# Patches and second attention in another order on the queues; last turn of the first attention and routing of its last six tiles reordered

**Profiler page.** How to read it: one execution, slowest core, us unless ns; L and a number is a source line. 1 busy time by engine, 2 the same in 40 slices (tenths; PEclk the granted TensorE clock), 3 DMA queues, 4 the chain that set the end, 5 groups by cost and what they waited for, 6 DMA issues and landing times.

```text
span 1227.2 us, 22643 instructions
## 1 busy us (share of the span) xinstructions
PE 1030.3 (84%) x7328; PEld 818.8 (67%) x7328; DVE 667.8 (54%) x1579; ACT 424.2 (35%) x884; POOL 328.2 (27%) x238
## 2 busy tenths in 40 slices
PE   5489979887279999999999995897889898685765
PEld 4368867776268888888888884554566565464643
DVE  0366636776734444444444443895656666554555
ACT  0245555663012222221212221454544545353314
POOL 0000000221542632543606002704333433312104
PEclk8799989998589999999999998998887989796977
DMA  6401144321265323144220001531101101020243
GB/s 239 149 38 48 51 141 151 98 95 40 86 169 185 119 64 142 45 145 147 65 95 27 31 22 57 172 110 45 28 26 34 30 26 28 21 78 27 63 164 113
DMA packets 68699, 104.84 MB, mean 85 GB/s; under 512 B 15141, under 2 KB 53637, under 8 KB 66285
## 3 DMA queue, kind: packets, MB, share of 16 engines
q1 hardware_dynamic: 44941, 52.13, 13.9%
q0 software_dynamic: 5904, 34.61, 7.9%
q10 hardware_dynamic: 17776, 17.04, 4.1%
HBM read 74.60 MB, written 30.41 MB: 86 GB/s over the span
## 4 chain that ended last, share of the span: by engine, by line
PE 66%; DVE 15%; issue 6%; ACT 4%; DMA 4%; ACTq 1%; POOL 1%; DVEq 0%; SPq 0%; POOLq 0%
PE psum L1733 19%; PE psum L1748 10%; PE psum L1589 6%; PE psum L1821 4%; PE psum L1741 3%; PE psum L1846 2%; PE psum L1653 2%; DMA work<-in_patches 2%; PE psum L1874 2%; PE psum L1859 2%; PE psum L1556 1%; ACTq L840 1%; PE psum L1884 1%; PE psum L1957 1%; PE psum L1899 1%
## 5 line engine op out<-in xcount | busy, mean ns | idle before, releaser
L1235 DVE TENSOR_TENSOR work<-work,psum 128x512 f32<-128x512 f32 x86 | 59.1, 688 | 218.4 <-ACT work L724 218.4
L1733 PE MATMUL psum<-w_high,xT_high 128*128 x344 | 139.4, 405 | 1.1 <-DVE xT_low L1229 1.1
L1733 PE MATMUL psum<-w_low,xT_high 128*128 x344 | 135.2, 393 | 0.0
L1733 PE MATMUL psum<-w_high,xT_low 128*128 x344 | 134.7, 391 | 0.0
L724 ACT ACTIVATE work<-psum 128x512 f32<-128x512 f32 x86 | 51.6, 600 | 206.8 <-PE psum L1733 206.8
L1748 PE MATMUL psum<-w_high,hidT_high 128*128 x344 | 103.6, 301 | 0.6 <-DVE hidT_low L1242 0.6
L1748 PE MATMUL psum<-w_high,hidT_low 128*128 x344 | 96.0, 279 | 0.0
L1748 PE MATMUL psum<-w_low,hidT_high 128*128 x344 | 96.0, 279 | 0.0
L522 POOL TENSOR_TENSOR w_low<-big,w_high 128x6144 fp32r<-128x6144 f32 x7 | 94.2, 13463 | 0.6
L520 POOL CAST w_high<-big 128x6144 fp32r<-128x6144 f32 x7 | 37.3, 5324 | 187.9 <-PE psum L1748 177.0
L1733 PEld LDWEIGHTS psum<-w_low,xT_high 128*128 128x128 f32 x344 | 64.8, 188 | 14.8
(11 more groups left out here) (293 smaller groups left out, 2288.9 us busy)
## 6 DMA issues: line engine op xcount, KB each, us to landing
big<-in_w_gu POOLq DMA_DIRECT2D x7, 2048.0 KB, 8.9
work<-v_scratch SPq DMA_DIRECT2D x32, 256.0 KB
big<-in_w_down POOLq DMA_DIRECT2D x7, 1024.0 KB, 11.5
work<-slot_in_scratch SPq DMA_DIRECT2D x43, 128.0 KB, 2.1
slot_out_scratch<-work ACTq DMA_DIRECT2D x43, 128.0 KB, 1.7
v_scratch<-work SPq DMA_DIRECT2D x18, 256.0 KB, 2.0
work<-in_rope SPq DMA_DIRECT2D x18, 192.0 KB, 2.4
work<-in_patches SPq DMA_DIRECT2D x8, 384.0 KB, 4.4
```

Of the source, the lines that this page charges most:

```text
L1235: nc.vector.tensor_tensor(hid[:, s, :], sil[:, s, :], psum[:, 2 * s + 1, :], ALU.mult).then_inc(S("hid_ready"), 1)
L1733: m = nc.tensor.matmul(psum[:, 2 * half + a, :], f32r(x_[:, s, k, :]), f32r(w_[:, ds(at + k * 2 * F + a * F + half * 512, 512)]), start=(k ...
```

**Starting point.**

- median of 3 runs: 1230.02 us (1228.55 to 1238.34)
- profiled execution: 1229.3 us, span 1227.2 us
- mean granted clock of PE: 0.909 of 2.4 GHz
- busy: PE: 1030.3 us (84%)
- busy: DVE, ACT, POOL: 667.8, 424.2, 328.2 us
- DMA: 104.84 MB

**Reference program.**

```python
h = tok(x, Wp, b)                    # 64 patches of 768 numbers an image, one matmul, + position table
h = concatenate([h, txt], axis=1)    # 16 images x 141 rows x 256
h = h + attn0(layernorm(h))          # 8 heads of 64; q and k normalised; exp(16 q.k - 16)
h = h + ffn0(layernorm(h))           # 8 experts, the best 2 of softmax(x w_gate); silu(g) * u, down
h = h + attn1(layernorm(h))          # rope; 16 heads of 16; softmax(q.k / 4)
h = h + ffn1(layernorm(h))           # each of 16 heads picks one image at each place; attention over the places; layernorm
return h
```

**Modification.** Three places are rewritten; the work is the same except where the counts of instructions are given.

- **Front.** The loop becomes a list. Four loads of two tiles' patches each (786 KB) go to four places at once, behind `w_tok`. Of the row vectors one of five is loaded at first, the others behind the first group of h and counted with it. Stores of tiles go on SP's queue, not ACT's. SP loads group 0 of h after tile 3, group 1 after tile 6, group 2 at the end. ACT's queue loads the text in two parts (6 and 10 images), and constants and weights ahead of the second part. DVE adds tiles 0 to 4, normalises group 0, adds tiles 5 to 7 and then makes the low halves of the weights; PE waits for these at its first projection.
- **Last turn of the first attention and the last six tiles.** In turn 15 PE stops after the values; ACT makes the last reciprocal ahead of a copy; DVE clips ahead of `norm2`. The o0 products of the last four tiles go to four banks. `choose` and `give_slots` run three times for two tiles each, where they ran for two and then four. The pad table is made first of the tables and has a signal of its own, for which SP's pad stores wait; SP waits for the tables behind them. The first expert's low halves are made ahead of the gates.
- **Second attention.** `scores_rest` goes ahead of `select1` on PE, `keep_vT` ahead of the third exponent on ACT.

```diff
-        pt = view(work, 0, 2, PK, P)
-        posb = view(work, 1536, D)
-        h0s = view(work, 1792, 2, D)
+        pt_places = (view(work, 0, 2, PK, P), *(view(work, 4912 + 1536 * n, 2, PK, P) for n in range(3)))
+        posb = view(wexp, 6400, D)
+        h0s = view(wexp, 6656, 2, D)
...
         @block.sync
-            with sp.Fori(0, IMAGES // 4) as i:
+            sp.dma_start(wtok_sb, w_tok).then_inc(S("pt_ld0"), 16)
+            for n in range(IMAGES // 4):
+                sp.dma_start(pt_places[n].rearrange("p o k n -> p o (k n)"), patches[2 * n:2 * n + 2, :, :, :].rearrange("o p k n -> p o (k n)")).then_inc(S(f"pt_ld{n}"), 16)
+                if n == 0:
+                    sp.dma_start(posb, pos_table).then_inc(S("tables_ld"), 16)
+                    sp.dma_start(rowv[:, 0, :], row_vectors[:, 0, :]).then_inc(S("tables_ld"), 16)
+
+            def load_group(g, tiles):
                 for s in range(2):
...
-            sp.wait_ge(S("h0_st"), 32)
-            for s in range(2):
-                sp.wait_ge(S(f"tok_st{s}"), 32 * (IMAGES // 4 + 1))
-            for g in range(GROUPS):
+                    sp.wait_ge(S(f"tok_st{s}"), 32 * ((tiles + 1 - s) // 2))
                 sp.dma_start(h[:, g * GT:(g + 1) * GT, :], h0_d[g * GT * P:(g + 1) * GT * P, :].rearrange("(t p) d -> p t d", p=P)).then_inc(S(f"h_ld{g}"), 16)
+
+            for t in range(IMAGES // 2):
+                sp.wait_ge(S("tok_ready"), t + 1)
+                for r in range(2):
+                    sp.dma_start(h0_img[2 * t + r, 0:PATCHES, :], h0s[64 * r:64 * r + 64, t % 2, :]).then_inc(S(f"tok_st{t % 2}"), 16)
+                if t == 3:
+                    sp.wait_ge(S("h0_st"), 16)
+                    load_group(0, 3)
+                    sp.dma_start(rowv[:, 1:5, :], row_vectors[:, 1:5, :]).then_inc(S("h_ld0"), 16)
+                if t == 6:
+                    sp.wait_ge(S("h0_st"), 48)
+                    load_group(1, 6)
+            load_group(2, IMAGES // 2)
...
-            sp.wait_ge(S("dve_did"), DID["tables_ready"])
+            sp.wait_ge(S("dve_did"), DID["pads_ready"])
             for e in range(EXPERTS):
...
             sp.wait_ge(S("zero_st"), 16 * (EXPERTS + 1))
+            sp.wait_ge(S("dve_did"), DID["tables_ready"])
...
         @block.scalar
-            act.wait_ge(S("pt_ld1"), 16)
-            act.dma_start(h0_img[:, PATCHES:SEQ, :], txt).then_inc(S("h0_st"), 16)
+            act.wait_ge(S("pt_ld0"), 32)
+            act.dma_start(h0_img[0:GT, PATCHES:SEQ, :], txt[0:GT, :, :]).then_inc(S("h0_st"), 16)
+            act.dma_start(const[:, :], constants).then_inc(S("w0_ld"), 16)
+            act.dma_start(wqkv_sb, w_qkv0).then_inc(S("w0_ld"), 16)
+            act.wait_ge(S("h0_st"), 16)
+            act.dma_start(h0_img[GT:IMAGES, PATCHES:SEQ, :], txt[GT:IMAGES, :, :]).then_inc(S("h0_st"), 16)
...
                 keep_vs0(b)
+                if b == IMAGES - 1:
+                    first_reciprocal(b)
                 if b >= 3 and b % 2:
                     keep_x2T(b - 3, 1)
-                first_reciprocal(b)
+                if b < IMAGES - 1:
+                    first_reciprocal(b)
...
-                exp1(b, s, 2)
                 if not first:
                     keep_vT(b)
+                exp1(b, s, 2)
...
         @block.vector
+            def keep_tok(t):
+                dve.wait_ge(S("tok_ps"), t + 1)
+                if t >= 2:
+                    dve.wait_ge(S(f"tok_st{t % 2}"), 32 * (t // 2))
+                nc.vector.tensor_tensor(h0s[:, t % 2, :], psum[:, t % 4, 0:D], posb, ALU.add).then_inc(S("tok_ready"), 1)
+
+            for t in range(5):
+                keep_tok(t)
...
-                dve.wait_ge(S(f"h_ld{g}"), 16)
+                dve.wait_ge(S(f"h_ld{g}"), 16 if g else 32)
...
+            for t in range(5, IMAGES // 2):
+                keep_tok(t)
+            dve.wait_ge(S("act_did"), W0_HIGH)
+            step(nc.vector.tensor_tensor(f32r(w0low), wqkv_sb, w0high, ALU.subtract))
+            dve.sem_inc(S("dve_did"), 1)
...
-                if b >= 3 and not even:
+                if b >= 3 and not even and b + 1 < IMAGES:
                     norm2(b - 3)
...
+            norm2(T12)
             dve.wait_ge(S("ao0_ready"), IMAGES - 1)
             divide0(IMAGES - 1)
...
+            dve.wait_ge(S("gate_ps"), T12 + 2)
+            step(keep_logits(T12, 2, 6, 0))
+            choose(T12)
             norm2(T16)
...
+            dve.wait_ge(S("gate_ps"), T14 + 2)
+            step(keep_logits(T14, 2, 0, 0))
+            choose(T14)
+            dve.wait_ge(S("gate_ps"), T16 + 2)
+            step(keep_logits(T16, 2, 3, 0))
+            choose(T16)
+            dve.wait_ge(S("rank_ps"), T14 + 2)
+            step(place_rank(2, 1, 0))
+            give_slots(T14)
+            dve.wait_ge(S("rank_ps"), T16 + 2)
+            step(place_rank(2, 0, 0))
+            give_slots(T16)
...
+            step(nc.vector.tensor_tensor(pad_tab[:, :], psum[0:1, 7, 0:EXPERTS], region[0:1, :], ALU.add))
+            dve.sem_inc(S("dve_did"), 1)
...
+            dve.wait_ge(S("s0_ps"), 2 * IMAGES)
+            for n in range(3):
+                dve.wait_ge(S("split"), n + 1)
+                w = slice(2048 * n, 2048 * n + 2048)
+                m = nc.vector.tensor_tensor(f32r(wlow[:, EXPW:][:, w]), wraw0[:, w], whigh[:, EXPW:][:, w], ALU.subtract)
+            m.then_inc(S("wexp_ready"), 1)
             step(nc.vector.tensor_tensor(gmix, top2[:, :, 1], top2[:, :, 0], ALU.subtract))
...
         @block.tensor
+            for t in range(IMAGES // 2):
+                if t % 2 == 0:
+                    pe.wait_ge(S(f"pt_ld{t // 2}"), 32 if t == 0 else 16)
+                if t >= 4:
+                    pe.wait_ge(S("tok_ready"), t - 3)
...
+                if first:
+                    pe.wait_ge(S("dve_did"), DID["w0low_ready"])
...
+            o0_tile(T14, 2)
+            pe.wait_ge(S("bank_read"), IMAGES - 2)
+            rank_tiles(T10, 2, 0)
+            o0_tile(T14 + 1, 3)
+            x2T_pair(T12, 1)
             pe.wait_ge(S("vs0_kept"), IMAGES)
-            o0_tile(T16 + 1, 4)
+            gate_pair(T12, 6, 0)
+            o0_tile(T16, 4)
+            o0_tile(T16 + 1, 5)
             x2T_pair(T14, 1)
-            pe.wait_ge(S("bank_read"), IMAGES - 1)
-            gate_pair(T14, 0)
-            x2T_pair(T16, 5)
-            gate_pair(T16, 0, D + 16)
-            pe.wait_ge(S("bank_read"), IMAGES)
+            gate_pair(T14, 0, 0)
             rank_tiles(T12, 2, 2, 0)
-            rank_tiles(T14, 4, 6, 0)
+            x2T_pair(T16, 7)
+            gate_pair(T16, 3, 0)
+            rank_tiles(T14, 2, 1, 0)
+            rank_tiles(T16, 2, 0, 0)
...
             def image1(b, s, turn, first=False, last=False):
...
                 transpose1(b, s, 1, first)
+                scores_rest(b, s)
                 if not first:
                     pe.wait_ge(S("wT_ready"), 6 * b + 3)
                     select1(b - 1, 1 - s)
-                scores_rest(b, s)
```

More of the change, by code:

```diff
@@ L344, in fusion_kernel @@
             "w0low_ready",
+            "pads_ready",
             "tables_ready",
@@ L364, in _ @@
         def _(sp):
-            sp.dma_start(wtok_sb, w_tok).then_inc(S("tables_ld"), 16)
-            sp.dma_start(posb, pos_table).then_inc(S("tables_ld"), 16)
-            sp.dma_start(rowv[:, :, :], row_vectors).then_inc(S("tables_ld"), 16)
-            with sp.Fori(0, IMAGES // 4) as i:
-                for s in range(2):
-                    t = 2 * i + s
-                    sp.wait_ge(S("tok_ps"), t + 1)
-                    sp.dma_start(pt[:, s, :, :], patches[ds(t, 1), :, :, :].rearrange("o p k n -> p (o k) n")).then_inc(S(f"pt_ld{s}"), 16)
@@ L974, in normed @@
                 return nc.vector.tensor_scalar(out_, h[:, t, :], mv[:, t, 0:1], rstd[:, ds(t, 1)], ALU.subtract, ALU.mult)
-            dve.wait_ge(S("tables_ld"), 48)
+            dve.wait_ge(S("tables_ld"), 32)
             step(nc.vector.tensor_tensor(posb, posb, rowv[:, 0, :], ALU.add))
-            dve.sem_inc(S("tok_ready"), 2)
-            with dve.Fori(0, IMAGES // 4) as i:
-                for s in range(2):
-                    t = 2 * i + s
-                    dve.wait_ge(S("tok_ps"), t + 3)
-                    dve.wait_ge(S(f"tok_st{s}"), 32 * (i + 1))
-                    nc.vector.tensor_tensor(h0s[:, s, :], psum[:, s, 0:D], posb, ALU.add).then_inc(S("tok_ready"), 1)
-            for s in range(2):
-                dve.wait_ge(S(f"tok_st{s}"), 32 * (IMAGES // 4 + 1))
-            dve.wait_ge(S("act_did"), W0_HIGH)
-            step(nc.vector.tensor_tensor(f32r(w0low), wqkv_sb, w0high, ALU.subtract))
-            dve.sem_inc(S("dve_did"), 1)
+            def keep_tok(t):
[5 more added lines that the diff above has]
+                keep_tok(t)
             def norm_group(g):
-                dve.wait_ge(S(f"h_ld{g}"), 16)
+                dve.wait_ge(S(f"h_ld{g}"), 16 if g else 32)
```

(25 more changed lines are left out.)

51 lines of the change are left out of this document (14 added, 37 removed).

**Predicted.** The prediction took PE to bound the kernel (66% of the chain). Gains of 17 (front), 10.5 (routing) and 16 (second attention) sum to 43.5 us, taking the 1227.2 span to 1183.7 and the time to 1186 us; range 1170 to 1202.

**Outcome.** Change in run time: -3.8%.

The median fell from 1231.72 us to 1185.44 (1182.93 to 1187.59, four executions each), a ratio of 0.962 with a 95% interval of 0.957 to 0.966. The profiled execution has a span of 1181.1 us, 46.1 less than before, and PE's mean granted clock rose from 0.909 to 0.93. The prediction said 1186. It hit the sum, and two of its three terms were wrong by 5 and 10 us in opposite directions, so that it came out so near is luck.

| | before | after | sooner |
|---|---|---|---|
| first projection, PE | 57.33 | 45.46 | 11.9 |
| division of image 0, DVE (second step) | 180.62 | 169.58 | 11.0 |
| first expert matmul, PE | 346.43 | 326.02 | 20.4 |
| first select1 of the loop, PE | 863.27 | 844.08 | 19.2 |
| last select1, PE | 1068.66 | 1022.99 | 45.7 |

A forecast was written before the change was run, and what follows sets the result against it.

The forecast's parts named there:

- the three stretches: Front, routing and second attention: the chain leaves PE there, and the change edits all three.
- A: Front: patch loads no longer wait for tiles, nor everything for the last store; first projection 17 us sooner, range 13 to 20.
- The worse bound: Front: a store lands only when what is queued ahead is out; first projection at 41.5, gain 15.8 us.
- Rival 3: Front: first group of h late, stores and h behind all loads on one queue; gain 8, time 1195 us; chance 0.05.
- B: First attention's last turn and routing: first low half of the expert's input 10.5 us sooner, DVE last; bounds 8 and 12.
- C: Second attention: shorter chain, 12.3 us an image at full clock, 13.2 at low; 16 us won, bounds 5 and 31.
- Rival 1: Second attention: PE is the bound, POOL does not hold the chain; time 1177 or 1171 us; chance 0.18.
- Rival 2: Second attention: chain keeps its length, select1 bound by the stores anyway; gain 5, time 1197 us; chance 0.12.
- Rival 4: Second attention: PE's clock at the lower level in every image, 18 us an image, time 1258 us; chance 0.015.
- Rival 5: All three edited stretches: no change, each of them would have to be hidden; chance 0.015.

The follow-up runs named there:

- stores_pool: Changed kernel with the eight tile stores on POOL's queue instead of SP's behind the patch loads; 1187.5 us, one execution.
- rowv_late: Changed kernel with the four row vectors loaded behind the third group of h and counted with it; 1186.1 us, one execution.
- best: Changed kernel with all edits the runs pointed to, among them stores on POOL's queue, eight tile places, folded rest-row division, later POOL bias; 1159.6 us, ratio 0.940.
- c_alone: Kernel before with only the second attention's edits (scores_rest ahead of select1, keep_vT ahead of the third exponent); 1208.0 us, ratio 0.981.
- c_pe_alone: Kernel before with only PE's edit of the second attention, scores_rest ahead of select1; 1219.3 us, ratio 0.989.
- b_alone: Kernel before with only the edits of the first attention's last turn and the routing; 1227.3 us, ratio 0.996.
- a_alone: Kernel before with only the front's edits (patches, tile stores, first group of h in the new order); 1221.0 us, ratio 0.989.
- key_halves: Changed kernel with POOL laying out an image's keys in four instructions of half the size instead of two; 1184.8 us, one execution.
- one_input: Changed kernel with DVE's last division of the rest rows folded into the masked product before it, which reads PSUM; 1175.9 us, ratio 0.955.

**Why the prediction was right, and where it was not.**

- **What bounds the kernel, and the three stretches:** right. The three edits gave the whole gain, and what lies between moved as a block: the experts end 20.0 sooner, where they began 20.4 sooner.
- **A, 17 forecast, 11.9 measured, outside its 13 to 20.** The step that failed is the landing of the first store. The worse bound had the queue empty at 20.4, the store of tile 0 landed near 21 and that of tile 2 near 24. The loads kept to it (19.1 on SP's queue, 21.2 on ACT's), but the stores landed at 24.4 and 27.5. The bound gave the first store 0.6 us behind the loads; it took 3.2 behind the later of them, and the 2.6 of a store alone had been left out. The second store took 3.1 behind the first, as forecast. stores_pool shows 4.8 of the first wait as the price of SP's queue; by what mechanism, with the queue's loads landed at 19.1, stays open. The next step, h and row vectors, took 6.0 for 5.2; rowv_late shows the row vectors as the one that ended last. From the statistics to the first projection 11.9 passed; the bounds hold 12.3, though the steps named there (6 to 7.2, 3.37, 0.8) make 10.2 to 11.4. PE began at 7.02, where 8.02 less 1.9 is 6.1 and the prediction has 6.6; it did not matter, since PE was not last. Rival 3, priced at a gain of 8, had the store late as it was, but for loads that no longer stood ahead of it.
- The rule of the Trainium skill, "DMA: Bandwidth & Descriptors", section "Queues, rings and completion order", that on each DMA engine one queue's descriptors are consumed in order and queues take turns, had spoken against the stores' new place. The runs agree with its direction: 11.4 on SP's queue, 6.6 on POOL's. The order within one queue does not account for the last 5.3 of the 11.4, when no load was left on SP's. The 15.8 that I worked out by it was still too good.
- **B, 10.5 forecast, 9.4 measured, inside its bounds.** The step that failed is small: the list of DVE was priced 1.4 too short. The division of image 15 came 2.8 sooner to its stage (2.6 forecast). From there to the slots of tiles 12 and 13 DVE took 13.9, as forecast. The last two chooses and ranks up to the pad table took 0.9 longer, from the tables to the low half it was 0.5. DVE was last, as said; in best, where its list is shorter, the low half waits 0.48 for ACT's copy.
- **C, 16 forecast, 26.5 measured, inside its 5 to 31.** The end gave 2.0, as forecast. The mis-sized term is the period, 162.6 forecast for thirteen and 152.2 measured. The step was the choice of 12.3 between two bounds: the division getting in between POOL's instructions (12.0), or behind its last (12.55). What happens is the first. The division ends at S+9.23 (864.91 from a select1 at 855.68) where I had S+9.5, and 2.5 later select1 starts: 11.7. That is 0.6 in ten images, 5.9. The other 4.5 are the three images that I had left at a lower clock. I had also taken the other ten of before as being at full clock, and seven of them were at 0.87. In after, c_alone and the six further runs on the changed kernel none of the thirteen images is below 1.00; in c_pe_alone, at 12.5 an image, four are, in b_alone six, in a_alone nine. So the full clock goes with the shorter image. That the smaller idle time of PE is what kept it up is argued, not shown.
- The rule of the Trainium skill, "SBUF — State Buffer", section "Who interferes with whom", that the shared port is held for one instruction, is the one that key_halves bears out: the division's time followed the length of POOL's single instruction (0.84 to 1.02 under pieces of 1.40, 0.3 to 0.65 under pieces of 0.77). By it C would have been 20, nearer than my 16. I had rated it as one bound of two because no row of before showed such a hand-over.
- **Rival 1** (PE the bound) was not the case, though after is close to it: 11.7 against the 11.1 of one_input. **Rivals 2, 4 and 5** are out: keep_vT's exponent alone is worth 0.8 an image, and the clock rose.
- **The sum** was right by errors that cancel: A -5.1, B -1.1, C +10.4, 2.0 lost between the stages that the sum did not hold, 0.4 won behind the last select1. From 43.5 that makes 46.1. The range did its work; the terms' own bounds failed in A. One slip in the chances: rivals 2 and 3 together (A 8, C 5) would still make some 23 us, nearly 2%, and not fall within 1%.

**What to carry to other kernels.**

Price a chain that goes round once an image by its links, and look in it for DVE products and scalings that work from SBUF to SBUF while POOL computes: they last to the end of POOL's instruction under way. The cure that paid most here (some 9 us by the two ratios, 0.962 and 0.955) was to fold it into a neighbour that reads PSUM, and the next was to place POOL's one long instruction where no such DVE instruction follows (the last gap fell from 12.97 to 7.23; 2.7 of this is PE's work, at a clock of 1.00 for 0.67). A store that others wait for was better off on another queue than on that of the bulk loads, but moving it alone won 1.7 us in the front and nothing in the whole; in best every tile has a place of its own, so that no tile waits for a store.

**What the runs showed of the hardware.**

- A DVE instruction of 104x32 or even 104x2 numbers can take 4 to 7.7 us under POOL: the two-operand product L1372 7.63 (0.19 alone), the scaling L1355 4.08 and 6.63 (0.17 alone). The Trainium skill, "SBUF — State Buffer", section "Who interferes with whom", names both forms, the product with two SBUF operands and the scaling; both sizes waited to the end of POOL's instruction. Under the same POOL instructions the reduction from SBUF kept its 0.59, and a product with one operand in PSUM its 0.3 (one_input).
- DVE gets in where one POOL instruction gives way to the next, also when they stand directly behind each other: 993.72 is the end of L557, 993.66 the start of L560, 993.77 the end of the division. With pieces of half the size it got in sooner (key_halves, 967.60 and 967.66).
- A 64 KB store that takes 2.6 us on a quiet queue kept the add that needed it waiting for 11.4 on SP's queue, behind 4.2 MB of loads of which the last landed 5.3 before it did, and for 6.6 on POOL's queue beside the same loads.
